# A fused gated-attention and mixture-of-experts block: fp32 probabilities and values in all batches, low halves straight from the bank, and a new timetable

### Which function is being tuned?

```python
# x (8, 512, 256), ctx_768 (8, 512, 192), all fp32
def _L0_xattn_ref(q, kv, Wq, Wk, Wv, Wo, bo):
    qp, kp, vp = q @ Wq.T, kv @ Wk.T, kv @ Wv.T
    qh, kh, vh = (_split_heads(qp), _split_heads(kp), _split_heads(vp))
    scores = jnp.einsum('bhqd,bhkd->bhqk', qh, kh) * scale
    attn = jax.nn.softmax(scores, axis=-1)
    ctx = jnp.einsum('bhqk,bhkd->bhqd', attn, vh)
    ...
    return ctx @ Wo.T + bo

def _L0_ffn_ref(x, ...):
    ...
    logits = _ln(xf, router_ln_scale, router_ln_bias) @ router_w.T + router_b
    probs = jax.nn.softmax(logits, axis=-1)
    topw, topi = jax.lax.top_k(probs, K)                     # K = 2 of 8
    topw = topw / jnp.sum(topw, axis=-1, keepdims=True)
    gates = jnp.zeros((T, E), xf.dtype).at[jnp.arange(T)[:, None], topi].set(topw)
    def expert(ls, lb, W1, B1, W2, B2):
        h = jax.nn.gelu(_ln(xf, ls, lb) @ W1.T + B1, approximate=False)
        return h @ W2.T + B2
    ...                                                      # all experts, weighed by gates

x = x + jnp.tanh(g_xattn[0]) * _L0_xattn_ref(_layernorm(x), ctx_768, ...)
x = x + jnp.tanh(g_ffn[0]) * _L0_ffn_ref(_layernorm(x), ...)
```

### Which lines change?

All eight batches weigh fp32 probabilities with fp32 values. So a unit has four fp32 products with 65 columns in place of twelve fp16 ones, ScalarE's copy of the turned probabilities is fp32, and the low half on VectorE is gone. VectorE alone takes the values out of the bank. The low halves of turned x and z, which GpSimd made from a second ScalarE copy, are now subtracted by VectorE from the bank itself. The inverse root of z's variance takes two GpSimd steps instead of seven. The side steps get new units, GpSimd's work a new order, and the first expert weights are split in units 7 and 9 instead of 13 and 14. ScalarE makes the high half for nine tiles instead of seven; nine tiles instead of seven are planned in the attention stage, and the two other plans are spread over tiles 4 to 8.

```diff
-SCALAR_HIGH = range(7)
-EARLY_TILES, SINGLE_TILES = 7, 3
-LATE_TILES, MIXED_TILES, PAIRS = 18, 7, 4
+SCALAR_HIGH = range(9)
+EARLY_TILES, SINGLE_TILES = 9, 3
+LATE_TILES, MIXED_TILES, PAIRS = 16, 7, 4
...
-        pT_hi, pT_lo = ([both.bitcast(F16)[:, i * S:(i + 1) * S] for both in pT] for i in range(2))
...
+        values = [v[:, :].rearrange("p (j h d) -> p j h d", j=NT_TOK, h=HEADS) for v in (v_z, v_y)]
...
-        UNIT_OF = {"oT0": 1, "oT1": 1.5, "xT0": 2, "out0": 2.5, "xT1": 3, "out1": 3.5, "k0": 5, "k1": 6, "q0": 7, "q1": 8,
-                   "zT0": 9.5, "zT1": 10, "v0": 11, "logits": 12, "v1": 13, "prefix": 15}
+        UNIT_OF = {"oT0": 1, "oT1": 1.5, "xT0": 2, "out0": 2.5, "xT1": 3, "out1": 3.5, "k0": 4.5, "k1": 6, "q0": 7, "q1": 8,
+                   "zT0": 9.5, "zT1": 10, "v0": 10.5, "logits": 12, "v1": 13, "prefix": 14}
...
-        AT = {"ctx_high": 0, "z_norm": (7, 7, 8, 8), "gap": 15, "w1_high": (4, 5), "x_stats": (6, 7, 8, 9), "x_norm": (13, 14, 14, 15),
-              "z_stats": (3, 3, 4, 4), "o_norm": (5, 9, 14), "w1_first": (4, 5, 10, 11)}
-        LAST_O_NORM = (5, 9, 13)
-        LAST_W2_HIGH = {0: (2,), 2: (3,), 3: (4,), 4: (5,), 5: (6,), 6: (7,), 11: (8,), 12: (9,), 13: (10,), 14: (11, 12)}
-        LAST_W2_LOW = {1: (2,), 3: (3,), 4: (4,), 5: (5,), 6: (6,), 7: (7,), 12: (8,), 13: (9,), 14: (10, 11)}
-        FIRST_W2 = {13: 0, 14: 1}
+        AT = {"ctx_high": 0, "z_norm": (7, 7, 8, 8), "gap": 14, "w1_high": (6, 9), "x_stats": (4, 4, 6, 7), "x_norm": (12, 12, 13, 13),
+              "z_stats": (3, 3, 4, 4), "o_norm": (5, 9, 13), "w1_first": (5, 6, 11, 12)}
+        LAST_W2_HIGH = {0: (2,), 2: (3,), 3: (4,), 4: (5,), 5: (6,), 6: (7,), 9: (8,), 10: (9,), 11: (10,), 14: (11, 12)}
+        LAST_W2_LOW = {1: (2,), 3: (3,), 4: (4,), 5: (5,), 6: (6,), 7: (7,), 10: (8,), 11: (9,), 12: (10,), 14: (11,)}
+        FIRST_W2 = {7: 0, 9: 1}
...
-        ROUTE = {(12, 3): (0, 1, 2, 3), (13, 0): (4, 5), (13, 1): (6, 7), (14, 0): (8, 9), (14, 1): (10, 11)}
+        ROUTE = {(12, 3): (0, 1, 2, 3), (13, 0): (4, 5, 6, 7), (13, 1): (8, 9, 10, 11)}
...
-                link(z_step, c + 1, pool.tensor_scalar(rs[:, 2, :], var, LN_EPS, None, ALU.add))
-                link(z_step, c + 2, pool.tensor_tensor(rs[:, 3, :], rs[:, 2, :], half[:, :], ALU.pow))
-                link(z_step, c + 3, pool.tensor_tensor(rs[:, 4, :], rs[:, 3, :], rs[:, 3, :], ALU.mult))
-                link(z_step, c + 4, pool.tensor_tensor(rs[:, 5, :], rs[:, 4, :], var, ALU.mult))
-                link(z_step, c + 5, pool.tensor_scalar(rs[:, 5, :], rs[:, 5, :], LN2_EPS, None, ALU.add))
-                link(z_step, c + 6, pool.tensor_tensor(rs[:, 6, :], rs[:, 5, :], half[:, :], ALU.pow))
-                link(z_step, c + 7, pool.tensor_tensor(rs[:, 7, :], rs[:, 3, :], rs[:, 6, :], ALU.mult))
+                link(z_step, c + 1, pool.tensor_scalar(rs[:, 2, :], var, 1.0 + LN2_EPS, LN_EPS * LN2_EPS, ALU.mult, ALU.add))
+                link(z_step, c + 2, pool.tensor_tensor(rs[:, 7, :], rs[:, 2, :], half[:, :], ALU.pow))
...
-            def turned_low(step):
-
-                dst_hi, dst_lo = {"xT": (xT_hi, xT_lo), "zT": (zrT_hi, zrT_lo)}[step.kind]
-                pool.wait_ge(turned_hi, step.k + 1)
-                pool.wait_ge(turned_copied, step.k - 1)
-                pool.tensor_tensor(dst_lo[:, step.half, :], turned[step.half], dst_hi[:, step.half, :], ALU.subtract).then_inc(turned_lo, 1)
...
+                w1_scale(pieces[0], 0)
                 if b > 0:
                     scale_of_z(b - 1)
-                if final:
-                    scatter(b - 2, (1,))
-                for n in w1_pieces(b)[:2]:
+                w1_scale(pieces[1], 1)
+                w1_low(pieces[0], 0)
+                if b + X_AHEAD < B and b > 0:
+                    scale_of_x(b + X_AHEAD)
+                w1_low(pieces[1], 1)
...
-                if step.kind in ("out", "logits", "prefix"):
+                if step.kind in ("v", "out", "logits", "prefix"):
                     return
                 act.wait_ge(side_mm, step.n + 1)
                 c, src = step.half, bank_m[step.bank]
-                if step.turned:
-                    act.activation({"xT": xT_hi, "zT": zrT_hi}[step.kind][:, c, :], src, ACT.Copy).then_inc(turned_hi, 1)
-                    if step in FIRST:
-                        return
-                    wait(act, turned_lo, step.k - 1)
-                    act.activation(turned[step.half], src, ACT.Copy).then_inc(turned_copied, 1)
-                elif step.kind in ("oT", "zT"):
-                    act.activation((oT_hi if step.kind == "oT" else zrT_hi)[:, c, :], src, ACT.Copy).then_inc(side_hi, 1)
-                elif step.kind == "v" and b == B - 1:
-                    act.activation(v_last[:, 2 * c:2 * c + 2, :, 0:HD], src.rearrange("p (j h d) -> p j h d", j=2, h=HEADS), ACT.Copy, scale=1.0 / W_SCALE).then_inc(side_hi, 1)
-                elif step.kind == "v":
-                    act.activation(v_hi[par][:, 2 * c:2 * c + 2, :, 0:HD], src.rearrange("p (j h d) -> p j h d", j=2, h=HEADS), ACT.Copy, scale=1.0 / W_SCALE).then_inc(side_hi, 1)
+                if step.kind in ("xT", "oT", "zT"):
+                    act.activation({"xT": xT_hi, "oT": oT_hi, "zT": zrT_hi}[step.kind][:, c, :], src, ACT.Copy).then_inc(side_hi, 1)
...
-                    act.activation(pT[t] if final else pT_hi[t], bank_t[t], ACT.Copy).then_inc(pT_hi_done, 1)
+                    act.activation(pT[t], bank_t[t], ACT.Copy).then_inc(pT_done, 1)
...
+            for j in range(6, EARLY_TILES - 1):
+                tile(j)
             act.wait_ge(tables, 3)
-            tile(6)
+            tile(EARLY_TILES - 1)
...
-                wait(pe, pT_hi_done if g >= (B - 1) * UNITS + 2 else pT_lo_done, g - 1)
+                wait(pe, pT_done, g - 1)
...
-                exact = b == B - 1
-                pe.wait_ge(pT_hi_done if exact else pT_lo_done, g + 1)
-                if exact and u == 0:
-                    pe.wait_ge(values_one, 1)
+                pe.wait_ge(pT_done, g + 1)
                 cols, pairs = slice(h * HDS, (h + 1) * HDS), []
                 for k in range(S // P):
                     keys = slice(k * P, (k + 1) * P)
-                    pairs += [(pT[t][:, keys], v_last[:, k, h, :])] if exact else three(pT_hi[t][:, keys], pT_lo[t][:, keys], v_hi[par][:, k, h, :], v_lo[par][:, k, h, :])
+                    pairs.append((pT[t][:, keys], values[par][:, k, h, :]))
                 products(bank_o[j % 2][:, cols], pairs).then_inc(pv_mm, 1)
...
+                if kind == "v":
+                    v.wait_ge(side_mm, step.n + 1)
+                    v.tensor_scalar(values[par][:, 2 * c:2 * c + 2, :, 0:HD], src.rearrange("p (j h d) -> p j h d", j=2, h=HEADS),
+                                    1.0 / W_SCALE, None, ALU.mult).then_inc(side_done, 1)
+                    return
                 v.wait_ge(side_hi, step.hi + 1)
-                if kind in ("oT", "zT"):
-                    hi, lo = (oT_hi, oT_lo) if kind == "oT" else (zrT_hi, zrT_lo)
+                if kind in ("xT", "oT", "zT"):
+                    hi, lo = {"xT": (xT_hi, xT_lo), "oT": (oT_hi, oT_lo), "zT": (zrT_hi, zrT_lo)}[kind]
...
-                        v.wait_ge(pT_hi_done, g + 1)
-                        v.tensor_tensor(pT_lo[t], bank_t[t], pT_hi[t], ALU.subtract).then_inc(pT_lo_done, 1)
...
-                plan(FULL_TILES, HALVES_AT, gone[:, 0:1], TILE, big, big_weight)
-                v.wait_ge(tables, 3)
...
             tile(3, 1)
             plan_mixed()
             tile(4, 0)
+            plan(FULL_TILES, HALVES_AT, gone[:, 0:1], TILE, big, big_weight)
+            v.wait_ge(tables, 3)
+            tile(5, 1)
             plan_halves()
-            tile(5, 1)
+            tile(6, 0)
+            plan(HALVES_AT, SLOTS, gone[:, 0:1], P, half_left, half_weight)
+            v.wait_ge(tables, 4)
+            tile(7, 1)
             plan_late()
-            tile(6, 0)
+            tile(8, 0)
             over_mixed(v, tile)
```

More of the change, by code:

```diff
@@ L150, in build @@
         rows_r = [sb(f"rows_r{i}", [P, 2, ROW]) for i in range(2)]
-        turned = [t[:, :, :].rearrange("p s n -> p (s n)")[:, 0:S] for t in rows_r]
         VALUES = NT_TOK * HEADS * HDS
         v_z, v_y = sb("v_z", [P, VALUES]), sb("v_y", [P, VALUES])
-        v_hi, v_lo = ([v[:, :].bitcast(F16)[:, i * VALUES:(i + 1) * VALUES].rearrange("p (j h d) -> p j h d", j=NT_TOK, h=HEADS)
-                       for v in (v_z, v_y)] for i in range(2))
+        values = [v[:, :].rearrange("p (j h d) -> p j h d", j=NT_TOK, h=HEADS) for v in (v_z, v_y)]
         z_aff = v_z[:, 0:DC * TILE].rearrange("p (c n) -> p c n", c=DC)
         z_hi, z_lo = (v_z[:, :].bitcast(F16)[:, i * DC * TILE:(i + 1) * DC * TILE].rearrange("p (c n) -> p c n", c=DC) for i in (2, 3))
-        v_last = v_y[:, :].rearrange("p (j h d) -> p j h d", j=NT_TOK, h=HEADS)
```

(116 more changed lines are left out.)

### What does the profiler show before the change?

The page is one execution under the profiler, slowest core; times in us unless marked ns, Lnnn a source line. Parts: engine busy times, 40 slices in busy tenths (PEclk is TensorE's granted clock), DMA queues, the critical chain, the costliest instruction groups (busy, mean ns, idle before and its releaser), DMA issues.

```text
span 768.0 us, 22695 instructions
## 1 busy us (share of the span) xinstructions
PE 711.1 (93%) x7218; PEld 597.3 (78%) x7219; DVE 595.5 (78%) x1431; ACT 448.3 (58%) x905; POOL 369.6 (48%) x337
## 2 busy tenths in 40 slices
PE   8798989898989897888999899998999999999995
PEld 6566776767676766787888788998998899989984
DVE  6787999889898988877578877767777677777763
ACT  3687889888888886777665343344433333333321
POOL 3586547878888887434336332231330433223323
PEclk9898999999999999988999999999999999999998
DMA  8653444645454545564336422454227423222313
GB/s 230 199 144 98 111 132 123 176 124 174 122 176 114 157 106 184 187 194 162 81 54 183 73 51 48 97 140 125 44 50 254 69 42 55 45 52 41 55 16 40
DMA packets 68720, 86.92 MB, mean 113 GB/s; under 512 B 7200, under 2 KB 61728, under 8 KB 68448
## 3 DMA queue, kind: packets, MB, share of 16 engines
q1 hardware_dynamic: 55120, 67.63, 30.4%
q0 software_dynamic: 13520, 18.23, 13.7%
HBM read 44.25 MB, written 29.00 MB: 95 GB/s over the span
## 4 chain that ended last, share of the span: by engine, by line
PE 52%; POOL 16%; DVE 10%; issue 9%; ACT 8%; DMA 2%; DVEq 1%; ACTq 0%; POOLq 0%; SPq 0%
PE psum L1051 47%; POOL expert_rows L728 4%; POOL stage L717 3%; PE psum L1134 2%; ACT arena L904 2%; PE psum L1178 1%; POOL arena L685 1%; DVE arena L1547 1%; PE psum L1074 1%; POOL arena L736 1%; ACT arena L922 1%; DVE late L1701 1%; DMA out<-v_y,y_idx 1%; DVE v_z L1672 1%; DVE neg_max L1647 1%
## 5 line engine op out<-in xcount | busy, mean ns | idle before, releaser
L980 ACT ACTIVATE late<-psum,b_s 128x256 f32<-128x256 f32 (+1 forms) x320 | 124.9, 450 | 139.3 <-PE psum L1051 139.2
L1051 PE MATMUL psum<-arena,late 128*128 x1728 | 194.6, 273 | 1.0 <-DVE late L1701 0.6
L1051 PE MATMUL psum<-v_z,w_hi 128*128 128x256 f16 (+1 forms) x1248 | 186.9, 262 | 4.2 <-DVE v_z L1681 3.9
L1051 PEld LDWEIGHTS psum<-arena,late 128*128 128x128 f16 x1728 | 168.7, 98 | 21.2 <-issue 1.8
L1051 PE MATMUL psum<-v_z,w_lo 128*128 128x256 f16 x496 | 135.5, 273 | 0.0
L1051 PEld LDWEIGHTS psum<-v_z,w_hi 128*128 x1248 | 116.6, 98 | 17.4 <-issue 6.0
L798 POOL DMA_INDIRECT acc_rows<-v_y,y_idx x36 | 58.0, 1611 | 132.9 <-DVE v_y L1727 108.7
L798 POOL DMA_INDIRECT out<-v_y,y_idx x34 | 54.1, 1591 | 125.6 <-DVE v_y L1727 85.2
L1701 DVE TENSOR_TENSOR late<-late 128x512 f16<-128x512 f32 x144 | 98.5, 692 | 6.2 <-ACT late L993 2.1
L904 ACT ACTIVATE arena<-psum,neg_max 128x512 f32<-128x512 f32 x128 | 88.2, 690 | 11.8 <-DVE neg_max L1647 11.8
L1647 DVE TENSOR_REDUCE neg_max<-psum 128x1 f32<-128x512 f32 x128 | 87.1, 681 | 10.1 <-PE psum L1051 9.0
(11 more groups left out here) (245 smaller groups left out, 1190.2 us busy)
## 6 DMA issues: line engine op xcount, KB each, us to landing
arena<-arena SPq DMA_DIRECT2D x96, 128.0 KB, 2.4
rows_r<-expert_rows SPq DMA_DIRECT2D x32, 260.0 KB
stage<-in_w1T SPq DMA_DIRECT2D x16, 512.0 KB, 5.9
arena<-in_x SPq DMA_DIRECT2D x8, 512.0 KB, 4.3
late<-in_x SPq DMA_DIRECT2D x8, 512.0 KB, 4.9
late<-in_w2T SPq DMA_DIRECT2D x8, 512.0 KB, 5.4
acc_rows<-late SPq DMA_DIRECT2D x8, 512.0 KB, 3.0
stage<-in_w2T SPq DMA_DIRECT2D x8, 512.0 KB, 5.2
```

What stands on the lines that cost most here:

```text
L980: last = act.activation(hid[:, m, cols], bank_h[m][:, cols], ACT.Gelu, bias=b1_s[:, bass.ds(e * HC + 2 * m + i, 1)], scale=1.0 / W_SCALE)
L1051: last = pe.matmul(dst, a, b_, start=start and i == 0, stop=stop and i == len(pairs) - 1)
```

### How fast was the old version?

| | |
|---|---|
| median of 3 runs | 768.72 us (767.2 to 770.43) |
| profiled execution | 769.73 us, span 768.0 us |
| TensorE busy | 711.1 us (93%) |
| TensorE weight load busy | 597.3 us (78%) |
| VectorE busy | 595.5 us (78%) |
| ScalarE busy | 448.3 us (58%) |
| GpSimd busy | 369.6 us (48%) |
| chain that ended last | TensorE 52%, GpSimd 16%, VectorE 10%, issue 9%, ScalarE 8% |

### What was predicted before the run?

TensorE and VectorE were both taken as close to full in the attention stage, with TensorE's waiting as what could be won. 13 us there plus 3 in the expert stage: 768.7 - 16 = 753 us, between 742 and 762.

### What happened to the run time?

Change in run time: +1.2%.

The changed kernel takes 778.57 us (777.28 to 781.25) against 769.5 us for the kernel before, measured beside it: a ratio of 1.0124, interval 1.0092 to 1.0157. The profiled execution has a span of 777.2 us, 9.2 us more than before.

A forecast was written before the change was run, and what follows sets the result against it.

The forecast's parts named there:

- The step that failed: Weighing, per unit: four fp32 products at 0.56 us of TensorE against 0.54 us for twelve fp16 ones, called even.
- VectorE's relief: Attention stage: about 57 us net leave VectorE, which was 88% busy.
- the 28 low halves of x and z: Work VectorE gets back: four per batch, about 0.68 us each, 19 us over seven batches.
- the 76 us of low halves of the probabilities: Work VectorE loses in the weighing: 683 ns in each of 112 units, 76 us in all.
- The idle time: TensorE in the attention stage: 8.3% idle over 263 us is 22 us, some 60% expected back, 13 us.
- The expert stage and the start: Expert stage: high halves of two more tiles on ScalarE and the plan in smaller pieces, an estimated 3 us.
- The range: Whole kernel: between 742 and 762 us, around the predicted 753 us.
- The rival named: Last batch's 2.6 us pace due to fp32 products: 112 units 0.25 us longer, about 797 us; chance of slower 0.05.

### Why was the prediction wrong?

**The main cause.** The kernel became slower, 778.57 us against 769.5, because an fp32 product of 128 by 65 holds TensorE 210 ns and an fp16 one 31 ns. Four of the first in place of twelve of the second make a unit's weighing 0.84 us long and not 0.37, and TensorE, already busy 91% of the attention stage (281.76 of 310.1 us), is the engine that the stage waits for: from 140 to 260 us it was idle for 9.9 us before and never after. With the fp32 weighing alone put into the old kernel it took 787.64 us; with the fp16 weighing alone put back into the changed kernel it took 768.14 us; with twelve fp16 products of the high halves in the changed kernel, and the same operations on the other engines, it took 743.83 us.

**The step that failed: "four fp32 products take 4 x 14.9/107 = 0.56 us, that is even".** The prediction set this against 12 x 7.6/170 = 0.54 us for twelve fp16 products, both read as busy time over records, and so took TensorE's own work as unchanged. The busy time per record was read well enough (139 ns; in the changed kernel 15.2/120 = 127). The count was wrong: an fp32 product is two records. The row used for it had 107 records beside 52 transposes, which come four to a unit: 13 units, so eight records per unit and not four (8.2, one unit being cut by the window). By that the term is 8 x 0.139 = 1.11 us. The price of the fp16 side was off too: busy time per record gave 0.54 us for twelve, the distance of starts gives 0.37. Recorded durations of pipelined matmuls (193 ns each) reach beyond the spacing (31 ns), and the last one's tail covers the start of the next work. So a term that the prediction had at some 2 us (112 x 0.02) and called even was in truth 112 x 0.47 = 53 us.

**VectorE's relief was real, but smaller.** The prediction took a net 57 us off VectorE. In the attention stage its busy time fell from 265.3 to 228.5 us, by 37, and over the whole execution by 43, as the expert stage gave 6 more. With the weighing alone changed in the old kernel it fell in the attention stage to 207.3, by 58; the rest of the change took 21 of that back, of which the 28 low halves of x and z are 28 x 0.69 = 19, as forecast. So the miss is in the 76 us of low halves of the probabilities. They weigh less than their recorded durations, because back-to-back operations of VectorE overlap in the records. These lines of the kernel before, from its timeline, last 0.68 us each and start 0.60 us apart:

```profile
160.05 0.68 DVE L1647 TENSOR_REDUCE neg_max<-psum 128x1 f32<-128x512 f32 x1
160.65 0.68 DVE L1512 TENSOR_TENSOR arena<-psum,arena 128x512 f16<-128x512 f32 x1
161.25 0.42 DVE L1335 BATCH_NORM_STATS2 stats<-arena 128x6 f32<-128x256 f32 x1
```

Each of the 112 operations that went shared about 0.08 us with the one before it and with the one behind it, 18 us in all (an estimate), which is what 76 is more than 58. This miss did not decide anything, as VectorE was no longer the fuller engine.

**The idle time was filled more than it was won back.** The prediction had 13 of 22 us back, since TensorE would wait less for the other engines. TensorE's idle time in the attention stage did fall from 28.3 to 5.8 us, by 22.5, but mostly because the fp32 products took its place: with the twelve high-half products in the changed kernel it fell to 18.9 only. The 53 us of added work lengthened the stage by 15.7, as busy time grew by 38.2 and not by 53, and 22.5 of idle time went. Most of the other 15 us are waits so short that the tails of the records cover them. In the traces, the distance from each matmul's start to the next, taken above the median of its group and as far as it lies within the recorded duration, adds up to 16.8 us before and 3.9 us after at full granted clock, 12.9 less. In the stretches of the stage at the lower of the two granted clocks, 1.2 GHz (18.0 us before, 8.4 us after), it adds up to 7.4 and 3.6.

**The expert stage and the start.** The prediction gave them 3 us. The expert stage became 4.3 us shorter, the start 2.2. In single executions of the four kernels with the rest of the change the expert stage took 425.3 to 428.2 us, and 429.9 and 431.8 in the two without it, so some of this gain is real. The start took 25.8 to 27.0 us in the four and 28.0 in the two, but its granted clock was 0.95 to 0.98 in the first and 0.89 to 0.90 in the others, so that part can be the clock. The gains were not separated into the nine tiles, the spread plan and the early weight splitting.

**The range would have held if the products had been even.** The kernel with twelve high-half products is nearly that case: TensorE has the weighing that the prediction assumed and the other engines what the change gives them. It has fp16 products in the last batch too; 16 x 0.47 = 7.5 us put back give about 751 us (an estimate), next to the 753 forecast. Its attention stage was 310.1 - 289.0 = 21.1 us shorter than before; less the same 7.5 that is 13.6, where the prediction had 13. Where VectorE was not relieved, with the old weighing in the changed kernel, the stage took 312.0 us and won nothing. So the mechanism, a relieved VectorE that lets TensorE wait less, is borne out, and one mis-sized term carried the error. That the two sums agree so closely is in part luck, as VectorE's relief was forecast at 57 us and was 37.

**The rival named was the right one.** The prediction gave 797 us, with a small chance, if the last batch's pace of 2.6 us per unit belonged to its fp32 products and not to the weight splitting beside them. The seven batches went from 2.39 to 2.56 us a unit, 0.17 of the 0.25 us that this side had, so about two thirds of it did belong to the products. The rest was the last batch's own: with the same fp32 products the whole batch went from 2.84 to 2.58 us a unit in the changed kernel. Its weight splitting had moved, and in the kernel before 6.8 of the 34 us that the prediction read ran at the lower granted clock; the two were not separated. Counting that row's records would have made this side the likeliest.

**Why an fp32 product costs this much.** With 33 of 65 columns streamed, the eight records of a unit took 0.81 us in place of 0.84 and the kernel 781.85 us, no faster. So each record costs about 0.84/8 = 105 ns whatever it streams: from the second to the third on they start 111 to 112 ns apart with either width, and of the four records of two fp32 products of only 8 columns, at 22.3 us of the changed kernel, the last three are 111 to 112 ns apart too. What remains is the load of 128 fp32 weight columns, an inference, since no run changed the load. The Trainium skill, in "TensorE: Matmul & The Clock Gate", section "LDWEIGHTS (loading the stationary operand)", puts a load at the number of columns over 1.2 in ns; for 128 columns that is 107 ns, an estimate by its formula. This trace agrees, with 105 on the mean and 112 between neighbours. Its section "Weight-path perf modes — Fast Weight Load (FWL) and DoubleRow" says that the fast load is on when there are 128 weights and the type is not FP32; the fp16 products here are indeed spaced 31 ns apart.

**Why the changed kernel with the old weighing is no faster than the one before.** Its VectorE has the low halves of the probabilities and those of x and z and is busy 37.7 of 40 us, against 35.2 to 35.4 before, and its share of the chain that ended last rose from 10% to 19%. So it seems that the move of x and z from GpSimd to VectorE pays only where VectorE has been relieved; the move was not tried without the new timetable.

### What carries over to other kernels?

Count the records of a group against something whose number per unit is known before a price per record is multiplied: here an fp32 matmul was two load-and-multiply pairs, and an fp32 transpose one. Price short pipelined matmuls by the distance between starts, not by busy time over count. For a narrow product with a fresh stationary operand each time, three fp16 products (93 ns) are cheaper on TensorE than one fp32 (210 ns), so splitting is worth its VectorE work as long as TensorE is the fuller engine.

### What did the runs show of the hardware that was not expected?

- An fp32 product of 128x128 weights and 65 columns is two records, 105 ns each on the mean of eight from start to start; with 33 columns 101 ns. The fp16 product with 65 columns takes 31 ns, so the whole fp32 product costs nearly seven times as much.
- In a row of fp32 products the records from the third on each start 111 to 112 ns behind the one before it, with 65, with 33 and with 8 columns alike. The fp16 products with 65 columns start 29 to 35 ns apart.
- Four fp32 transposes of 128 columns took 163.13 - 162.69 = 0.44 us, 110 ns each, and stand as one record each: as much as one record of an fp32 product.
- Back-to-back operations of VectorE on 512 columns are recorded with 0.68 us and start 0.60 us apart.
- Two fp16 products of 512 columns took 163.56 - 163.13 = 0.43 us, the price of two fp32 products of 65 columns.
